# Feed-forward network, gated part: the rounded high parts copied by ScalarE, the low parts made one item later

## The edit

ScalarE makes the copy into the high part of an item after the tanh of the next item; VectorE makes the low part of an item after the gate product of the next. The last item of a half is finished right behind its gate product. A new semaphore `pair_hi` counts the copies. Before the first tanh of the second half ScalarE waits for the W3 products of the first half, which read A.

```diff
 @block.scalar
+    def high(half, o, t):
+        i = pair_at[half, o, t]
+        p = pieces[half, PAIR_, o, t]
+        act.wait_ge(gate_s, i + 1)
+        nc.scalar.copy(outputs[PAIR_][0][:, o, cols(t)], tmp[p % TMP][:]).then_inc(pair_hi, 1)
 ...
                 act.wait_ge(pair_ps, 2 * i + 1)
                 wait(act, half_s, i - 1)
+                if c.half and c.o == 0 and t == 0:
+                    act.wait_ge(w3_ps, DC * TPH * c.half)
                 nc.scalar.activation(th[i % 2][:], PS[:, 2 * (i % 2), 0:T], ACT.Tanh, scale=s1h[:, c.o:c.o + 1]).then_inc(tanh_s, 1)
+                if last:
+                    high(*last)
+                last = c.half, c.o, t
+                if c.o == FC - 1 and t == TPH - 1:
+                    high(*last)
+                    last = None
 @block.vector
+    def low(half, o, t):
+        p = pieces[half, PAIR_, o, t]
+        hi, lo = (b[:, o, cols(t)] for b in outputs[PAIR_])
+        dve.wait_ge(pair_hi, pair_at[half, o, t] + 1)
+        nc.vector.tensor_tensor(lo, tmp[p % TMP][:], hi.bitcast(F32), ALU.subtract).then_inc(x_cut, 2)
 ...
                 nc.vector.scalar_tensor_tensor(tmp[p % TMP][:], hf[i % 2][:], s12[:, c.o:c.o + 1], g2, ALU.mult, ALU.mult).then_inc(gate_s, 1)
-                dve.wait_ge(gate_s, i + 1)
-                cut_piece(c.half, PAIR_, c.o, t, tmp[p % TMP][:])
+                if last:
+                    low(*last)
+                last = c.half, c.o, t
+                if c.o == FC - 1 and t == TPH - 1:
+                    low(*last)
+                    last = None
```

More of the change, by code:

```diff
@@ L1365, in ffn0 @@
     TPH = WINDOW.n // HALVES
-    scales, w_cut, x_cut, pair_ps, tanh_s, half_s, gate_s, d_ps, gelu_s, w3_ps, x_done, done_s = (
+    scales, w_cut, x_cut, pair_ps, tanh_s, half_s, gate_s, pair_hi, d_ps, gelu_s, w3_ps, x_done, done_s = (
         core.sem("f0_" + n) for n in
-        "scales w_cut x_cut pair_ps tanh half gate d_ps gelu w3_ps x_done done".split())
+        "scales w_cut x_cut pair_ps tanh half gate pair_hi d_ps gelu w3_ps x_done done".split())
     chunks = W.chunks
```

## What the kernel has to compute

```python
h = silu(tlin(x, w1_w, w1_s)) * tlin(x, w2_w, w2_s)      # 256 -> 1024, the gated part
h = gelu(tlin(h, h1_w, h1_s))                            # 1024 -> 1024
h = gelu(tlin(h, h2_w, h2_s))                            # 1024 -> 1024
return tlin(h, w3_w, w3_s)                               # 1024 -> 256; tlin(x, w, s) = (x @ w.T) * s
```

## Where the time went without the edit

| | us |
|---|---|
| median of 3 runs | 1668.45 (1663.35 to 1732.71) |
| profiled execution, its own time | 1657.34 |
| span of its slowest core | 1655.5 |
| TensorE busy in the span | 1454.5 (88%) |
| VectorE busy | 946.8 (57%) |
| ScalarE busy | 652.2 (39%) |

### Its profile

One profiled execution on the slowest core, in us unless ns is written; L12 is line 12 of the kernel. 1 busy time (PEld: TensorE's weight loads), 2 busy tenths in 40 slices (PEclk: granted clock), 3 DMA queues, 4 the chain that ended last, 5 costly groups with the idle time before them and its releaser, 6 DMA issues. The chain is left out here.

```text
span 1655.5 us, 31620 instructions; the slowest of 8 cores (1640.4 to 1655.5 us)
## 1 busy us (share of the span) xinstructions
PE 1454.5 (88%) x13140; PEld 1038.4 (63%) x13140; DVE 946.8 (57%) x1890; ACT 652.2 (39%) x1243; POOL 139.5 (8%) x234
## 2 busy tenths in 40 slices
PE   6699999999999837899998999987797799798978
PEld 2585444444444314899998999845685455485547
DVE  5458888888788126943449443375322455455545
ACT  2413666666666603211102111158332345424541
POOL 2100212121212200000000000000000000400022
PEclk9776999999999968999999999989898899899999
DMA  6273333232420031211102121020398300010000
GB/s 183 96 195 65 54 47 59 42 59 43 64 37 9 7 97 39 76 55 61 57 27 70 64 61 55 20 61 1 102 234 214 121 1 1 1 48 7 1 1 17
DMA packets 83446, 101.37 MB, mean 61 GB/s; under 512 B 22244, under 2 KB 66884, under 8 KB 81639
## 3 DMA queue, kind: packets, MB, share of 16 engines
q1 hardware_dynamic: 69490, 94.74, 23.1%
q0 software_dynamic: 9216, 2.18, 1.0%
q10 hardware_dynamic: 4630, 2.95, 0.7%
HBM read 85.72 MB, written 13.21 MB: 60 GB/s over the span
## 5 line engine op out<-in xcount | busy, mean ns | idle before, releaser
L1112 DVE TENSOR_REDUCE a0s_mx<-PS 128x1 f32<-128x512 f32 (+3 forms) x688 | 350.2, 564 | 68.8 <-PE PS L1167 62.4
L1142 ACT ACTIVATE a0s_PT<-PS 128x1024 f32<-128x1024 f32 (+1 forms) x208 | 201.4, 993 | 103.8 <-PE PS L1190 99.8
L1167 PE MATMUL PS<-a0s_KS,a0s_QS 49*128 49x512 f32 (+3 forms) x688 | 218.0, 432 | 2.0 <-PEq L685 2.0
L1206 PE MATMUL PS<-a0s_PT,a0s_VU 128*17 128x384 f32 (+3 forms) x1856 | 191.8, 430 | 0.4 <-ACT a0s_PT L1142 0.4
L1190 PE MATMUL PS<-a0s_QS,a0s_KS 51*128 51x512 f32 (+3 forms) x640 | 164.3, 419 | 2.1 <-ACT a0s_PT L1142 1.9
L1167 PEld LDWEIGHTS PS<-a0s_KS,a0s_QS 49*128 49x128 f32 x688 | 115.9, 200 | 71.6 <-DVE a0s_mx L1112 55.4
L1425 PE MATMUL PS<-f_B,f_w_hi 128*128 128x420 f32 x384 | 138.3, 360 | 16.9 <-DVE f_tmp L1514 8.9
L1466 ACT ACTIVATE f_tmp<-PS,f_sh 128x420 f32<-128x420 f32 x64 | 39.2, 612 | 256.1 <-PE PS L1427 256.1
L1427 PE MATMUL PS<-f_B,f_w_lo 128*128 128x420 f32 x384 | 137.0, 357 | 0.0
L1426 PE MATMUL PS<-f_B,f_w_hi 128*128 128x420 f32 x384 | 136.6, 356 | 0.0
L1427 PE MATMUL PS<-f_A,f_w_lo 128*128 128x420 f32 x320 | 113.0, 353 | 0.0
(11 more groups left out here) (250 smaller groups left out, 2457.3 us busy)
## 6 DMA issues: line engine op xcount, KB each, us to landing
strip<-kpad SPq DMA_DIRECT2D x32, 600.0 KB, 6.7
f_raw<-in_h SPq DMA_DIRECT2D x32, 512.0 KB, 3.5
a0s_QS<-q_parts SPq DMA_DIRECT2D x29, 256.0 KB, 5.2
k_parts<-a0p_parts SPq DMA_DIRECT2D x16, 256.0 KB, 4.5
q_parts<-a0p_parts SPq DMA_DIRECT2D x8, 512.0 KB, 6.9
f_raw<-in_w SPq DMA_DIRECT2D x16, 256.0 KB, 2.6
a0s_KS<-k_parts SPq DMA_DIRECT2D x29, 128.0 KB, 5.5
a0s_QS<-q_parts SPq DMA_DIRECT2D x29, 128.0 KB, 5.4
```

Of the source, the lines that this page charges most:

```text
L1112: nc.vector.tensor_reduce(mx[h % 2][:, q, 2 * j + half:2 * j + half + 1], ps[:, 0:width(q, j, half)], AX_X, ALU.max).then_inc(p1_read, 1)
L1142: nc.scalar.activation(pt[:, :, lo:(qc + 1) * T0], PS[:, at:at + 2, lo - qc * T0:T0], ACT.Exp).then_inc(exp_done, 1)
L1167: nc.tensor.matmul(ps[:, 0:w], QS[h % RING][tile(half, STK), q * P:(q + 1) * P], KS[h % RING][tile(half, STK), j * T0:j * T0 + w], start=n ...
L1206: mm = nc.tensor.matmul(PS[32 * g:32 * g + HD0 + 1, OB, i0 * P:T0], VU[h % RING][:, kt], probs[:, g, i0:], start=(kt == 0), stop=(kt >= ends),
```

## A guess before measuring

VectorE was taken to bound the gated feed-forward stretches until TensorE takes over; 32 items times 0.41 is 13 us, cut to about 11, so 1668 - 11 = 1657 us, range 1646 to 1667, within 2% at 0.95.

## Measured

Change in run time: -1.0%.

| | before | after |
|---|---|---|
| median, us | 1665.9 (1662.67 to 1732.71, 4 runs) | 1647.49 (1645.61 to 1651.32, 4 runs) |
| profiled execution, its own time | 1657.34 | 1647.45 |
| span of its slowest core | 1655.5 | 1645.7 |

The ratio after to before is 0.9899, 95% interval 0.9867 to 0.9931: faster by 0.7 to 1.3%.

What follows compares the result with a forecast made beforehand.

Steps and rivals of the forecast that it cites:

- VectorE sets the pace and TensorE waits 0.9 us per chunk: Gated feed-forward stretches: VectorE busy 44.05 and 43.80 of 46.0 us, 5.52 us per chunk; TensorE needs 4.6 us, idles about 0.9.
- The copy's removal is worth 0.42 us per item, and a chunk falls to about 4.7 us: VectorE's queue: without the rounding copy, 0.42 us less per item; chunk about 4.7 us, about where TensorE's 4.6 us takes over.
- 0.8 us in each of 16 chunks, less a little at the ends, makes 11 us: Gated stretches: 32 items times 0.41 is 13 us, cut by TensorE's bound to some 0.8 us per chunk, about 11 us.
- ScalarE has room for the copy: ScalarE, per item: a copy of about 768 ns plus the tanh's 613 ns, together 1.4 us of 2.3 us, fits.
- The path from an item's matmuls through tanh, `hf` and gate product is short against two items: Gated stretches: this loop takes 3.2 us against the 4.6 us that PSUM's two sets of banks allow, so it does not bind.
- Nothing behind the stage gives the gain back: After the gated stage: TensorE needs the last pieces only late in its first H1 product; the rest keeps the 11 us gain.
- The feared chain between the engines: ScalarE's copy waits for the gate, VectorE for the copy: about 1 us more per item, 1700 us; chance of slower 0.03.

## Review

### Why the prediction was right

The main cause: in the two pair stages VectorE's queue set the pace, and the change took it below TensorE's. A chunk (two items and the cut of one chunk of weights) took VectorE 5.52 us and TensorE 24 matmuls at 0.191 us, 4.59 us. After the change it takes 4.59 to 4.60 us, TensorE is busy 40.00 of 40 us in both stages, and the network takes 405.1 us where it took 417.6. Three runs carry this. With other work taken off VectorE instead (the rounding copies of the weights, 7.9 us) the network fell by 6.7 us, to 410.9. With both measures together it took 404.5 to 404.8 us, hardly less than with the change alone, since TensorE was already the bound. And with the parts merely made one item later, all on VectorE, it fell only to 414 us.

Point by point:

- VectorE sets the pace and TensorE waits 0.9 us per chunk: right where TensorE waits, but it does not wait in every chunk. On the core whose rows were read it was held for a gate product 11 times in 16 chunks (11 to 13 times on the eight cores), nine times for 0.73 to 0.94 us and twice for 1.74 us, 11.6 us in all. After the change the view has no such wait.
- The copy's removal is worth 0.42 us per item, and a chunk falls to about 4.7 us, about where TensorE takes over: a term that was mis-sized. The forecast counted the copy's own slot and overlooked what the later order gives. The copy had to wait for the gate product it read, 0.68 us from start to start; an operation that reads nothing fresh follows after 0.57 us. With the later order alone this gave 5.28 us per chunk instead of 5.52. The changed queue by itself needs per item 0.62 + 0.57 + 0.51 = 1.70 us, and with 1.07 us for the weights 4.47 us per chunk, an estimate from start-to-start times, below TensorE's 4.59. So a chunk gained 0.93 us and not 0.8.
- 0.8 us in each of 16 chunks, less a little at the ends, makes 11 us: near the 12.5 us measured, with some luck. It had too many chunks (the first two of a half gain little or nothing, which 16 times 0.93 = 14.9 us shows as well), and it left out the chunks in which VectorE cuts 1024 columns of weights instead of 512. One such chunk in each half held TensorE for 1.74 us, about twice as long as the others. Even after the change it takes VectorE 5.40 us and holds TensorE for some 0.2 us.
- ScalarE has room for the copy: right, with room to spare. The forecast took 768 ns from a copy of 431 columns that writes with a stride. The copy here writes contiguous columns and takes 534 ns; with the tanh it is 1.15 us of a 2.3 us item, and ScalarE stands idle 1.25 us before most tanhs. The Trainium skill, "VectorE: DVE Perf Modes", section on the TRN2 errata, lists ScalarE from SBUF to SBUF at 224 cycles plus one per element at 1.2 GHz, an estimate of 537 ns for 420 columns; the trace agrees, with 534 ns.
- The path from an item's matmuls through tanh, `hf` and gate product is short against two items: right, though its four terms (1.16, 0.61, 0.58 and 0.65 us) add up to 3.0 us and not to 3.2.
- Nothing behind the stage gives the gain back: right within the network. TensorE's matmuls of H1 take 73.05 us from the first start to the last both before and after, and both halves gained alike (6.1 and about 6.4 us).
- The feared chain between the engines (the copy waits for the gate product, then VectorE for the copy) is real, but not in this form. With the copy on ScalarE at the same item, not one later, VectorE stood idle 0.68 us per item, a chunk took 6.00 us and the network 424.7 to 426.2 us, 8 us more than before. The forecast priced it at 1 us per item, 32 us; 0.25 us per item was what it cost over the kernel before, since the low part came 1.33 us behind the gate product instead of 1.10. In the change VectorE waited for a copy only at a stage's end (0.4 us in all).
- The time: 1657 us with 1646 to 1667 was forecast, 1647.49 us measured, near the low edge. The network's 12.5 us accounts for a ratio of 0.9925; measured were 0.9899 (0.9867 to 0.9931) and, on a second occasion, 0.9895 (0.9845 to 0.9945). The rest of the way to the middle of these intervals was not found in any stage and is open. At the same granted clock the mean span of a core fell by an estimated 11.3 us on the second occasion and 15.8 us on the first, so the rest is no larger than the difference between the occasions. In one execution the cores reach the network up to 14.6 us apart, and the slowest core is what is timed.

The Trainium skill's "Perfetto Trace Analysis", section "Optimizing Scalar/DVE Operations", says that an operation is faster on VectorE where a performance mode of it is available, but that moving work to ScalarE may make sense when VectorE is saturated. This case agrees with the advice: VectorE's copy took 379 ns, ScalarE's takes 534 ns, and the slower copy made the kernel faster. Whether VectorE's copy ran in such a mode no run here shows.

### What to carry to other kernels

Before moving an operation to an idle engine, add up the start-to-start times of the bound engine's queue for one period and compare them with the next engine's: the gain ends where that one takes over (here 5.52 to 4.59 us), and a second relief is then worth next to nothing (6.7 us alone, about 0.5 us on top). Then look in which periods the next engine really waits: here 11 of 16, and those with a larger weight cut cost about twice as much as the others. An operation moved out of the middle of a dependent run may need its consumer moved one item later: here, without that, the round trip cost more than the operation had (8 us slower instead of 12.5 us faster). Judge such a change by the stage's own time in the trace, which here repeated to 0.3 us while the whole time of a core varied by 10 us and more.

### What the runs showed of the hardware

- On VectorE, an operation of 420 columns that reads the result of the scalar_tensor_tensor just in front of it starts 0.68 us after that one's start, and one that does not read it 0.57 us after: a dependence between neighbours costs about 0.11 us, more than a quarter of the copy's 0.38 us. The copy itself shows both: 0.68 us behind the product that it reads, 0.57 us when it was made one item later.
- Operations listed at 0.59 to 0.60 us let an independent successor start 0.51 us after their own start, so busy times overlap and queues are to be summed by starts, not by durations.
- A hand-over to ScalarE and back, with a copy of 0.54 us between, left VectorE idle for 0.68 us.
